# Reordering the opening of a fused two-layer kernel, and a ring of four places in its tail

**Trace summary.** How to read it: one execution, slowest core, us unless ns; L and a number is a source line. 1 busy time by engine, 2 the same in 40 slices (tenths; PEclk the granted TensorE clock), 3 DMA queues, 4 the chain that set the end, 5 groups by cost and what they waited for, 6 DMA issues and landing times.

```text
span 617.2 us, 13500 instructions
## 1 busy us (share of the span) xinstructions
PE 588.9 (95%) x5498; PEld 497.6 (81%) x5498; DVE 380.4 (62%) x676; ACT 346.0 (56%) x876; POOL 212.9 (34%) x226
## 2 busy tenths in 40 slices
PE   4799999999999999999998999999999999999995
PEld 2688888888888888888887878888788888788885
DVE  4877778777877556887845254261515276683475
ACT  0678668866885544553556453454445456555551
POOL 0672544254426503753524040131403026532200
PEclk9799999999999999999999999999999999999999
DMA  7760000000000139345002030112110001200023
GB/s 201 282 266 19 1 3 2 3 1 3 1 2 2 35 129 282 121 153 187 21 0 70 1 103 2 35 37 69 53 52 1 2 0 37 83 20 1 0 88 120
DMA packets 13677, 38.36 MB, mean 62 GB/s; under 512 B 2320, under 2 KB 3856, under 8 KB 13008
## 3 DMA queue, kind: packets, MB, share of 16 engines
q1 hardware_dynamic: 13376, 36.46, 18.0%
q10 hardware_dynamic: 240, 1.05, 0.7%
HBM read 36.39 MB, written 1.11 MB: 61 GB/s over the span
## 4 chain that ended last, share of the span: by engine, by line
PE 84%; DVE 6%; ACT 5%; DMA 2%; issue 1%; ACTq 0%; POOL 0%; SPq 0%; DVEq 0%
PE ps L1604 21%; PE ps L1606 19%; PE ps L1605 19%; PE ps L1722 8%; PE ps L1922 5%; PE ps L1681 3%; PE ps L1699 2%; PE ps L1910 2%; PE ps L1711 2%; DMA work<-in_cols 1%; DVE strm_lo L1422 1%; ACT strm_hi L969 1%; PE ps L1760 1%; DVE work L1134 1%; ACT w_hi L687 1%
## 5 line engine op out<-in xcount | busy, mean ns | idle before, releaser
L535 POOL TENSOR_TENSOR w_lo<-raw_w,w_hi 128x1024 fp32r<-128x1024 f32 x24 | 59.0, 2477 | 157.0 <-ACT w_hi L687 137.2
L1422 DVE SCALAR_TENSOR_TENSOR strm_lo<-ps,col,strm_hi 128x512 fp32r<-128x512 f32 x32 | 24.0, 750 | 103.5 <-ACT strm_hi L969 102.6
L1604 PE MATMUL ps<-w_hi,act_hi 128*128 128x512 f32 (+1 forms) x192 | 74.8, 389 | 4.1 <-DVE act_lo L1581 1.6
L1606 PE MATMUL ps<-w_hi,act_lo 128*128 128x512 f32 (+1 forms) x192 | 72.2, 376 | 0.0
L1605 PE MATMUL ps<-w_lo,act_hi 128*128 128x512 f32 (+1 forms) x192 | 72.0, 375 | 0.0
L954 ACT ACTIVATE work<-ps,col 128x512 f32<-128x512 f32 x64 | 43.9, 689 | 44.6 <-PE ps L1606 44.6
L1604 PE MATMUL ps<-act_hi,w_hi 128*128 128x512 f32 x160 | 63.5, 397 | 3.4 <-ACT work L954 2.0
L1606 PE MATMUL ps<-act_hi,w_lo 128*128 128x512 f32 x160 | 62.4, 390 | 0.0
L1605 PE MATMUL ps<-act_lo,w_hi 128*128 128x512 f32 x160 | 62.4, 390 | 0.0
L1722 PE MATMUL ps<-raw_w,xT 128*128 128x256 f32 x256 | 61.3, 380 | 0.0
L1722 PEld LDWEIGHTS ps<-raw_w,xT 128*128 128x128 f32 x256 | 46.3, 190 | 5.3
(11 more groups left out here) (204 smaller groups left out, 1429.4 us busy)
## 6 DMA issues: line engine op xcount, KB each, us to landing
raw_w<-in_w_attn SPq DMA_DIRECT2D x20, 512.0 KB, 3.6
raw_s<-in_w_moe SPq DMA_DIRECT2D x11, 384.0 KB, 5.3
work<-comb_dram SPq DMA_DIRECT2D x21, 128.0 KB, 2.9
raw_w<-in_w_qkv SPq DMA_DIRECT2D x4, 512.0 KB, 5.9
raw_w<-in_w_o SPq DMA_DIRECT2D x1, 2048.0 KB, 8.8
work<-comb_dram SPq DMA_DIRECT2D x8, 256.0 KB, 5.6
raw_s<-in_w_ffn SPq DMA_DIRECT2D x8, 256.0 KB, 2.7
bd<-in_w_ada SPq DMA_DIRECT2D x1, 1536.0 KB, 6.4
```

The lines of the kernel that those rows point to most:

```text
L535: G.tensor_tensor(flat(w_lo[:, slot]), raw, flat(f32(w_hi[:, slot])), ALU.subtract).then_inc(s_piece_lo, 1)
L1422: V.scalar_tensor_tensor(flat(strm_lo[:, n % SS]), ps[:, 4 + n % 2, :], c_("bv", 4 * UNITS[u][0] + h), flat(f32(strm_hi[:, n % SS])), ALU. ...
L1604: mm(dst, ah, bh, start=start and i == 0, stop=False, **flags)
L1606: last = mm(dst, al, bh, start=False, stop=stop and i == len(terms) - 1, **flags)
```

**Timings so far.**

| what | value |
|---|---|
| median of 3 runs | 622.01 us (619.24 to 624.11) |
| profiled execution, its own time | 619.07 us |
| its span | 617.2 us |
| TensorE busy | 588.9 us (95%) |
| VectorE, ScalarE, GpSimd busy | 62%, 56%, 34% |
| TensorE busy, 12.15 to 26.90 us | 9.89 us, clock 0.77 |
| TensorE busy, 26.90 to 38.50 us | 10.07 us, clock 0.85 |
| TensorE busy, 38.50 to 48.39 us | 9.81 us, clock 0.83 |
| TensorE busy, 48.39 to 69.15 us | 20.76 us, clock 1.00 |
| TensorE busy, 590.00 to 617.20 us | 20.77 us, clock 0.95 |
| transposes of x on VectorE | 2.49 us from 8.11 us |
| first evictions of the convolution | ScalarE from 21.22 us, VectorE from 22.36 us |
| second tile's projection begins | 49.62 us |

**Reference program.**

```python
x = x + L0_ffn(L0_cond(x, cond[:, None, :], b), ...)
x = x + L1_ffn(L1_cond(x, cond, ...), ...)

def L0_cond(x, w, b):            # depthwise causal convolution over the sequence, 32 taps
    y = conv_general_dilated(x, w, (1,), padding=[(K - 1, 0)], feature_group_count=D)
    return y + b

def L0_ffn(hidden, ...):         # attention, 16 query and 4 key heads of 128, then experts
    h = rmsnorm(hidden, attn_norm_w)
    q, k, v = h @ q_w.T, h @ k_w.T, h @ v_w.T
    q, k = rope(rmsnorm(q, q_norm_w)), rope(rmsnorm(k, k_norm_w))
    hidden = hidden + softmax(causal(q @ k.T * scale)) @ v @ o_w.T
    ...                          # 8 experts, the best 2 of each token
def L1_cond(x, timestep_embed, ...):
    ada = timestep_embed @ ada_w + ada_b       # the modulation: shifts, scales, gates
    ...                          # attention and a feed-forward part, both modulated
def L1_ffn(x, A, B, Wr, br):     # 8 low-rank experts, the best one of each token
    h = einsum('nd,erd->ner', x, A)
    y = einsum('ner,eor->neo', h, B) / 64
    return y[best expert] * weight
```

**Change tried.** The wait for the columns goes from ahead of the shifted rows' loads. The two casts of the mask go ahead of VectorE's transposes. Of the convolution's second round (tiles 2 to 7, eight parts on each engine) ScalarE takes one part at once and seven after tile 0's projections are copied; VectorE takes two, then four, and the last two after the rotations of tile 0. The low parts of pieces 4 and 5 go from GpSimd to VectorE. The modulation products go to bank 3, half behind the first turn and half behind the second, with other banks for tile 0's turns. In the tail, units 4 and 5 use the second half of the split buffers, and the first low part of the second half of units no longer waits behind the next share.

```diff
+        QK_BANK0 = (2, 0, 1, 2, 0)
+        POOL_LO = 4
+        def hmk_at(n):
+            half_ = BANK if MR <= n < MR + 2 else 0
+            return n % 2, slice(half_, half_ + BANK)
+        def qk_bank(t, k):
+            return (QK_BANK if t else QK_BANK0)[k]
...
@@ gpsimd
-            for i in range(NPROJ):
+            for i in range(POOL_LO):
                 piece_lo(i, raw0(i), i)
@@ scalar
-            act.wait_ge(ld_cols, 16)
             for g in range(BT - 1):
                 act.dma_start(shifts[SEQ * g:SEQ * (g + 1), :], flat_w(g, run)).then_inc(ld_shifts, 16)
...
-            take_conv(Y_FIRST)
+            take_conv(conv_parts, Y_FIRST)
+            take_conv(conv_parts[0:1], Y_REST)
             take_y(0)
             square_y(0)
             for i in range(3, NPROJ):
                 piece0_hi(i)
-            take_conv(Y_REST)
...
                     for k in range(3, NPROJ):
                         take_proj(s, k)
+                    if s == 0:
+                        take_conv(conv_parts[1:], Y_REST)
                     take_qkT(s)
...
             def hmk_hi(n):
                 act.wait_ge(s_hmk32, n + 1)
-                act.wait_ge(s_lora_up, MR)
-                if n >= 2:
+                act.wait_ge(s_lora_up, NL if n >= MR else MR)
+                if 2 <= n < MR:
                     act.wait_ge(s_hmk_used, n - 1)
-                A(act_hi[:, n % 2, 0:BANK], hmk[:, n % 3, :], ACT.Copy).then_inc(s_hmk_hi, 1)
+                if n >= MR + 2:
+                    act.wait_ge(s_hmk_used, n - 3)
+                A(act_hi[(slice(None), *hmk_at(n))], hmk[:, n % 3, :], ACT.Copy).then_inc(s_hmk_hi, 1)
@@ vector
             link(V.tensor_tensor(block_mask, rep(edge[:, 1, :], PAIR), over(odd, SEQ), ALU.mult))
+            V.tensor_copy(ident_r[:], ident).then_inc(s_mask_ready, 1)
+            V.tensor_copy(causal_r[:], k_("causal")).then_inc(s_mask_ready, 1)
             dve.wait_ge(ld_x, 16)
...
+            def first_lo(i):
+                dve.wait_ge(s_piece_lo, i)
+                dve.wait_ge(s_piece_hi, i + 1)
+                V.tensor_tensor(flat(w_lo[:, i]), raw0(i), flat(f32(w_hi[:, i])), ALU.subtract).then_inc(s_piece_lo, 1)
...
-            V.tensor_copy(ident_r[:], ident).then_inc(s_mask_ready, 1)
-            V.tensor_copy(causal_r[:], k_("causal")).then_inc(s_mask_ready, 1)
             dve.wait_ge(s_conv_mm, 1)
-            take_conv(Y_FIRST)
+            take_conv(conv_parts, Y_FIRST)
+            take_conv(conv_parts[0:2], Y_REST)
             y_lo(0)
-            take_conv(Y_REST)
+            take_conv(conv_parts[2:6], Y_REST)
+            for i in range(POOL_LO, NPROJ):
+                first_lo(i)
...
                     dve.wait_ge(s_ada_mm, 1)
-                    V.tensor_tensor(ada[:], ps[:, 4, 0:NADA * BATCH]...
+                    V.tensor_tensor(ada[:], ps[:, Y_BANK, 0:NADA * BATCH]...
                                     over(c_("adab", 0, NADA), BATCH), ALU.add).then_inc(s_ada_ready, 1)
+                    take_conv(conv_parts[6:], Y_REST)
...
             share(0)
-            for n in range(1, NL):
+            for n in range(1, MR):
+                share(n)
+                share_lo(n - 1)
+            share_lo(MR - 1)
+            share(MR)
+            for n in range(MR + 1, NL):
                 share(n)
                 share_lo(n - 1)
             share_lo(NL - 1)
@@ tensor
             def turn_y(t):
                 conv_taken(1 if t < Y_FIRST.stop else 2)
+                if t == 1:
+                    pe.wait_ge(s_ada_ready, 1)
...
-                    if k < 3:
+                    if t == 0 and k >= 3:
+                        pe.wait_ge(s_qkT_copied, k - 2)
+                    elif k == (2 if t == 0 else 3):
+                        pe.wait_ge(s_v0_ready, t + 1)
+                    elif t == 0:
+                        pe.wait_ge(s_squares, 1 + 4 * (3, 5)[k])
+                    elif k < 3:
                         pe.wait_ge(s_squares, (4 * QK + 1) * t + 1 + 4 * (k + 3))
...
             def scores0(t):
                 if t == 0:
-                    pe.wait_ge(s_ada_ready, 1)
                     pe.wait_ge(s_mask_ready, 2)
+                    conv_taken(2)
...
-                    pe.wait_ge(ld_ada, 32)
-                    conv_taken(2)
-                    for n in range(NADA):
-                        ...   # the modulation products, all behind the projection, bank 4
...
                     if s == 0:
-                        turn_qk(0, range(QK))
+                        turn_qk(0, (0,))
+                        pe.wait_ge(ld_ada, 32)
+                        pe.wait_ge(s_squares, 1 + 4 * 4)
+                        modulation(range(NADA // 2))
+                        turn_qk(0, (1,))
+                        modulation(range(NADA // 2, NADA)).then_inc(s_ada_mm, 1)
+                        turn_qk(0, (2, 3, 4))
                         turn_y(1)
                     scores0(s)
...
```

More of the change, by code:

```diff
@@ L714, in piece0_hi, with take_conv @@
                 A(flat(w_hi[:, i]), raw0(i), ACT.Copy).then_inc(s_piece_hi, 1)
[L716 to L719, removed]
+            conv_parts = [(q, b) for q in range(PAIR) for b in range(BT)]
+            def take_conv(parts, tiles):
+                for q, b in parts:
+                    A(*conv_out(q, b, tiles), ACT.Copy).then_inc(s_y_act, 1)
             def take_y(t):
@@ L765, in take_qkT @@
                     act.wait_ge(s_qkT_in_psum, f + 1)
-                    A(qkT[:, k * BANK:(k + 1) * BANK], ps[:, QK_BANK[k], :], ACT.Copy).then_inc(s_qkT_copied, 1)
+                    A(qkT[:, k * BANK:(k + 1) * BANK], ps[:, qk_bank(t, k), :], ACT.Copy).then_inc(s_qkT_copied, 1)
                     if k == (3 if t >= 1 else 4) and t + 1 < TILES:
@@ L1135, in _, with take_conv @@
                                 ALU.mult).then_inc(s_toep, 1)
[L1137 to L1140, removed]
+            conv_parts = [(q, b) for q in range(PAIR, 2 * PAIR) for b in range(BT)]
+            def take_conv(parts, tiles):
+                for q, b in parts:
+                    V.tensor_copy(*conv_out(q, b, tiles)).then_inc(s_y_dve, 1)
+            def first_lo(i):
+                dve.wait_ge(s_piece_lo, i)
+                dve.wait_ge(s_piece_hi, i + 1)
+                V.tensor_tensor(flat(w_lo[:, i]), raw0(i), flat(f32(w_hi[:, i])), ALU.subtract).then_inc(s_piece_lo, 1)
             def y_lo(t):
@@ L1234, in _ @@
                     dve.wait_ge(s_ada_mm, 1)
-                    V.tensor_tensor(ada[:], ps[:, 4, 0:NADA * BATCH].rearrange("p (n b) -> p n b", n=NADA),
+                    V.tensor_tensor(ada[:], ps[:, Y_BANK, 0:NADA * BATCH].rearrange("p (n b) -> p n b", n=NADA),
                                     over(c_("adab", 0, NADA), BATCH), ALU.add).then_inc(s_ada_ready, 1)
+                    take_conv(conv_parts[6:], Y_REST)
                     dve.wait_ge(s_ada_ready, 1)
@@ L1580, in share_lo @@
                 dve.wait_ge(s_hmk_hi, n + 1)
-                V.tensor_tensor(act_lo[:, n % 2, 0:BANK], hmk[:, n % 3, :], f32(act_hi[:, n % 2, 0:BANK]),
+                V.tensor_tensor(act_lo[(slice(None), *hmk_at(n))], hmk[:, n % 3, :], f32(act_hi[(slice(None), *hmk_at(n))]),
                                 ALU.subtract).then_inc(s_hmk_ready, 1)
             share(0)
-            for n in range(1, NL):
+            for n in range(1, MR):
[4 more added lines that the diff above has]
+            for n in range(MR + 1, NL):
                 share(n)
@@ L1672, in turn_qk @@
                     pe.wait_ge(s_roped, f + 1)
-                    if k < 3:
+                    if t == 0 and k >= 3:
[5 more added lines that the diff above has]
+                    elif k < 3:
                         pe.wait_ge(s_squares, (4 * QK + 1) * t + 1 + 4 * (k + 3))
-                    elif k == 3:
-                        pe.wait_ge(s_v0_ready, t + 1)
                     else:
@@ L1680, in turn_qk @@
                     for h in range(4):
-                        last = nc.tensor.transpose(ps[:, QK_BANK[k], h * DH:(h + 1) * DH],
+                        last = nc.tensor.transpose(ps[:, qk_bank(t, k), h * DH:(h + 1) * DH],
                                                    qr[:, k * BANK + h * DH:k * BANK + (h + 1) * DH], ident)
@@ L1746, in logits0, with modulation @@
                 last.then_inc(s_glog, 1)
+            def modulation(ns):
+                for n in ns:
+                    for m in range(DK):
+                        last = mm(ps[:, Y_BANK, n * BATCH:(n + 1) * BATCH], wada[:, m, n * P:(n + 1) * P], cond[:, m, :],
+                                  start=(m == 0), stop=(m == DK - 1))
+                return last
             keep_warm(12, 0)
@@ L1753, in _ @@
                     proj(s, range(NPROJ - 2 if s >= 1 else NPROJ))
-                if s == 0:
-                    pe.wait_ge(ld_ada, 32)
-                    conv_taken(2)
-                    for n in range(NADA):
[L1759 to L1762, removed]
```

(5 more changed lines are left out.)

**Effect.** The edit saved 0.58% of the run time.

| | before | after |
|---|---|---|
| median of 19 runs each | 621.97 us | 618.23 us |
| lowest to highest | 618.97 to 625.82 us | 616.09 to 620.88 us |
| profiled execution | 619.07 us, span 617.2 us | 617.99 us, span 615.3 us |
| second projection begins | 49.62 us | 49.72 us |

The ratio is 0.9942, with a 95% interval of 0.9924 to 0.996: 3.7 us faster, where 6.8 us were forecast.

A forecast was written before the change was run, and what follows sets the result against it. TensorE was taken to bound the loop over the eight token tiles, so reaching and leaving it counted. 622.0 - 4.7 (opening) - 2.3 (tail) = 615.0, stated as 615.2 us, within 612.2 and 618.8.

The forecast's parts named there:

- the main mechanism: Opening: ScalarE's second-round evictions (4.17 us) delay the first projection's copies; leaving one part of eight moves first rotation from 34.58 to near 31.5 us.
- The shifted rows sooner: Opening: dropping the wait for the columns issues the rows' loads 2 us sooner; transposes share the memory, so 1.2 us taken.
- The casts: Opening: two casts (2.43 and 2.28 us) move into VectorE's idle stretch before the transposes; its 1.1 us eviction lag goes.
- The modulation products: Opening: 5.44 us of TensorE work goes into waits for the rotations; both paths end together near 43.3 us.
- The slower end that had been named: First tile: TensorE's clock stays at 1.2 GHz and late evictions follow, near 626 us; slower by over 1% had chance 0.04.
- The tail: Tail: TensorE's waits of 1.19 and 0.39 us go, shares finish sooner and output stores start earlier, about minus 2.3 us.
- the opening without the rows: Opening less the rows' 1.2 us; the whole opening was minus 4.7 us, second projection from 49.62 to near 45 us.

**Why the range held by a little and the forecast gain was twice the measured one.**

The forecast was 615.2 us, a gain of 6.8; the measured time is 618.23 us, a gain of 3.7 us (0.9942, interval 0.9924 to 0.996). The range ended at 618.8 us, so it held by 0.6 us only, with one step of the wrong sign inside it; that is luck in part. More than 1% faster had the largest chance (0.54) and did not come. The direction and the main mechanism were right.

**The main cause of the gain** is that ScalarE evicts seven of its eight later parts of the convolution after the first tile's projection (VectorE two of its eight after the rotations). With these put early again, the rest of the change kept and the wait for the columns restored, the time rose from 616.32 to 618.77 us: 2.5 us, or 1.7 to 2.9 us with the kernel before of each group taken in (ratios to it 0.9914, 0.9887 to 0.994, and 0.996, 0.9937 to 0.9983; the intervals overlap by 0.0003). In that trace 3.66 us of evictions stand ahead of ScalarE's first copies, and TensorE waits 2.69 us for its sums of squares ahead of the fifth weight piece. The kernel before waited 1.50 us there, the three traces with the late evictions not at all. The traces, one execution each, show where the time goes (us; the rows' wait is that of the shifted rows' loads for the columns):

| kernel | convolution ends | from its end to the first rotation | from the first rotation to the second projection |
|---|---|---|---|
| before | 21.12 | 13.46 | 15.04 |
| before, new tail alone | 22.63 | 13.83 | 16.88 |
| before, rows' wait dropped alone | 24.42 | 14.26 | 16.61 |
| before, casts moved alone | 22.92 | 12.33 | 18.46 |
| the whole change | 24.97 | 10.15 | 14.60 |
| the change, rows' wait restored | 23.36 | 10.36 | 16.89 |
| the same with the old tail | 21.05 | 10.22 | 16.97 |
| the change, rows' wait restored, evictions early | 22.90 | 11.95 | 19.28 |

The time to the first rotation repeats within 0.2 us in the three kernels with the late evictions, 3.3 us under the kernel before; about 1.7 of these go with the order of the evictions and 1.1 with the casts. The last column differs by 2 us between executions, and there the reordering as a whole shows no gain (14.6 to 17.0 us beside 15.0 to 16.9); with the evictions early it is 19.28 us.

**The shifted rows sooner, forecast as minus 1.2 us, cost time.** Dropping the wait that held their loads back was to bring the rows sooner, and the transposes of `x` were to share the memory with them. This is the step that failed: forecast to give 1.2 us, it cost 1.9 us, and these 3.1 us are as large as the whole miss of 3.0. Without their wait for the columns the rows' loads were issued at 0.71 us, ahead of the constants and of `x`. The total to load was the same, but `x` landed at 12.04 us, where the transposes had begun at 8.11 us before, so 2.49 us of transposes that used to hide behind the rows' arrival now stood in the chain. The constants came at 6.31 us instead of 4.26. Dropping the wait alone from the kernel before raised the time from 621.52 to 625.21 us (1.0065, interval 1.0039 to 1.0091); restoring it in the changed kernel gave 616.32 us against 618.23 (ratios 0.9914 and 0.9942, whose intervals overlap). Nor did the rows come clearly sooner: the load that waits for the last of them was issued at 12.27 and 12.01 us in the two traces without the wait, and between 12.01 and 13.92 us in the six with it, where `x` was there by 7.6 to 9.2 us. The convolution ended at 24.97 and 24.42 us without the wait and between 21.05 and 23.36 us with it. The forecast had named the sharing, and priced it at 0.8 of the 2 us by which the loads were issued sooner; it took nearly all of them, and `x` came 4 us later as well. The page "DMA: Bandwidth & Descriptors" of the Trainium skill says in "Issuing engines are not separate DMA queues" that transfers issued by different engines run on the same 16 DMA engines and interleave; the trace agrees, with `x` taking 10.4 us to land instead of 6.4.

**A second price came behind the first.** With the Toeplitz blocks late, VectorE's table products fell beside GpSimd's subtraction and took 5.22 us instead of 0.89; the two casts had been in that place before and took 2.43 and 2.28 us, against 0.23 and 0.17 us elsewhere. "SBUF — State Buffer" of the Trainium skill ("SBUF: two separate sides") says that VectorE and GpSimd share a port pair: when VectorE works in a two-port mode, or reads two SBUF inputs beside a GpSimd instruction that reads SBUF too, whichever starts first holds the pair for its whole instruction and the other is fully blocked. The lengths fit that: one GpSimd subtraction takes 2.4 us (7.22 us for three), about as long as a cast beside it. What counted was that the work stood beside GpSimd, not which work it was. In the changed kernel the table products ended before the convolution did, so this price itself was hidden; with the wait dropped alone VectorE's evictions began 2.1 us behind the end of the convolution, and the table products stood in the chain.

**The casts gave nothing alone.** They held VectorE's evictions 1.1 us behind ScalarE's, and moving them was to remove that lag. Moved alone they gave 623.29 us beside 622.26 (1.0011, interval 0.9982 to 1.0039). The lag did vanish, and the first rotation came 1.1 us sooner behind the convolution; but TensorE then waited 3.06 us for ScalarE in the projection, and matmuls after that wait took 0.63 us instead of 0.39. Its modulation products took 7.26 us; with the casts in their old place they took 5.44, 6.38 and 7.35 us in three executions, so the longer stretch can't be put down to the casts.

**The modulation products were hidden in one trace and ended the path in others.** Forecast: 5.44 us put into waits for the rotations, first rotation at 30.3 us, both paths ended near 43.3, second projection near 45 us, so 14.7 us from the first rotation on. The changed kernel took 14.60 us: its products ran at the upper clock level (2.84 and 2.83 us), and VectorE's rotations and two late evictions ended last, as forecast. In the kernel with the old tail and the wait restored the first rotation began at 31.27 us, as forecast without the rows' 1.2 us, but the second half of the products took 5.16 us and the second projection began at 48.24 us, 2.3 us behind what 14.7 us would have given. By the windows of another execution of that opening, with the new tail (us, then busy us of TensorE with its matmuls, weight loads, VectorE, ScalarE and GpSimd, then TensorE's granted clock, DMA share and GB/s):

```profile
36.00:40.00 4.00, 4.00 (x33) 3.63 (x33) 3.86 (x7) 3.95 (x20) 3.14 (x4) 1.00 1.01 430
40.00:44.00 4.00, 4.00 (x23) 4.00 (x21) 3.90 (x6) 3.71 (x8) 3.85 (x2) 0.53 0.93 383
44.00:48.00 4.00, 4.00 (x20) 4.00 (x20) 2.68 (x7) 1.20 (x2) 0.18 (x1) 0.50 0.51 205
```

The clock was at its lower level, 1.2 GHz, through the second half of these products and the last turns. There the products did not leave the path; they ended it. The slower end that had been named, near 626 us with the clock low through the first tile, did not come: in the trace of the changed kernel the clock was 1.00 from 28 to 44 us and 0.57 in the 4 us behind.

**The tail, forecast as minus 2.3 us, gave less:** 1.2 us by the medians with and without it (616.32 and 617.51 us; 0.5 to 1.4 us with the kernel before of each group taken in), 0.8 us alone on the kernel before (620.68 beside 621.52 us, not clear of nothing), and about 1.8 us by the traces. The shares and the low parts do finish sooner, the last low part 2.3 us, and the first store is issued 2.3 us earlier. But the waits of TensorE that were to go, 1.19 and 0.39 us, did not go whole: in the four traces with the new tail 0.70 to 0.84 us are left, each ending 0.1 us behind a low part, against 0.80 to 1.58 us in the four with the old one.

**The start of the sum was uneven.** The gains were worked out from the trace of an execution of 619.07 us and subtracted from a median of 622.0. That execution's modulation products took 5.44 us; three others with the same order of work around them took 7.35, 7.26 and 6.38 us, and their second projections began at 53.34, 53.71 and 55.29 us instead of 49.62. This goes some way to explain why the traces of before and after show no gain in the opening and the medians do. Which part of it the reorder removes and which the clock gives by chance, one trace of each can't say.

Without the dropped wait the sum would have read 616.2 us, beside 616.32 us measured. Part of that agreement is errors that cancel: the opening without the rows was forecast to give 3.5 us and gave 4.0 by the ratio (0.9936, the change with the wait restored and the old tail), and the tail gave less than its 2.3.

**What to carry to other kernels.**

A wait that a load doesn't need for its data may still keep it behind other transfers: before dropping such a wait, ask which transfer it then overtakes, and whether that one feeds more work than the one sent ahead. Order loads by the work that has to follow them; here the blocks hung on the rows, but VectorE had 2.49 us of transposes ahead of them, and these hung on `x`. Take a baseline for a stretch of a few microseconds from more than one trace, and compare the profiled execution's own time with the median first.

**What had not been expected of the hardware.**

- TensorE's granted clock fell to the lower level while the profile has it busy all the time. In the windows shown it was busy 4.00 of 4.00 us in every one and fell from 1.00 to 0.53 and 0.50 in the stretch of the modulation products; in the 4 us ahead of them it was busy 4.00 us too, at 1.00. Half of these products, 24 matmuls, took 2.84 us at the upper level and 5.16 us at the lower.
- The same opening code reached its second projection at 49.62 and 53.34 us in two executions. The last shifted rows landed at 12.12 and 13.90 us, and the modulation products took 5.44 and 7.35 us. What sets either is not settled.
- Time and granted clock go together from execution to execution. Of the 57 executions of the kernel before beside the experiments, the ten with a mean clock of 0.990 or more took 617.8 to 620.9 us and the ten with 0.978 or less 622.8 to 624.3 us. Which of the two brings the other, these numbers don't say.
- The convolution stops for 1.06 to 2.47 us in its middle, in all eight traces, with nothing that the profile shows as awaited (1.53 us before, 2.44 us in the changed kernel). No run here was made to find its cause.
